# A quarter of the gathers by target moved from the attention loop into setup and node features

## The chip, the cores and the metric

The kernel runs on one core of a Trainium2 chip. The metric is the time of one execution on the device, in microseconds; lower is better. The core has five engines: PE (TensorE, matmuls), DVE (VectorE, elementwise work, reductions and scans), ACT (ScalarE, functions and copies), POOL (GpSimd) and SP (SyncE, which here only issues DMAs). All gathers and scatters by index are indirect DMAs that POOL issues, one instruction for 128 rows.

## The reference, cut to what matters

A graph with 100,000 nodes of 16 features and 50,000 edges, sorted by target, goes through four graph layers, each with a residual and a layer norm before it:

```python
edge_index = jnp.stack([src, dst])
h = jnp.maximum(_layernorm(x, axis=-1), 0.0)
x = x + _L0_gnn_ref(h, edge_attr_16, ...)      # attention over the edges of a target
h = jnp.maximum(_layernorm(x, axis=-1), 0.0)
x = x + _L1_gnn_ref(h, src, dst, edge_weight)  # messages summed at the source
h = jnp.maximum(_layernorm(x, axis=-1), 0.0)
x = x + _L2_gnn_ref(h, edge_attr_8, ...)       # an edge network
h = jnp.maximum(_layernorm(x, axis=-1), 0.0)
x = x + _L3_gnn_ref(h, edge_index, ...)        # three GCN layers and three dense ones
```

In the first layer each edge makes two 16 x 16 matrices of its 16 attributes, one for the attention's exponent and one for the message; both are multiplied with the source's features h[src], and a softmax runs over the edges with one target. In the second layer a message of an edge needs the rows of both its ends, x[src] and x[dst].

## The kernel before, in words

Edges are padded to 392 tiles of 128 (ET), nodes to 784 tiles. The program is a row of stages with a barrier of all engines between two of them: setup, node features, attention, message sum, edge layer, three GCN stages and a last stage over the nodes. Each stage is a block in which every engine has its own program, written out in order; semaphores tie the engines together. No scheduler moves anything: what stands first in an engine's program is issued first.

Setup (`setup`, L262) loads the targets in three shifts, marks the first and last edge of each target, counts, and fills the table of attention's node rows (a0) with zeros by DMAs on ACT's queue. It ends with a round trip of the counts through DRAM (L304 to L306, L326 to L329, L377). Node features (`features`, L381) go through the 784 node tiles in 14 steps of 56: load x, a layer norm and ReLU on DVE, and a store of x and h side by side into the table xh. POOL has no work in these two stages.

Attention (`attention`, L446) runs over 98 chunks of C = 4 edge tiles, two chunks per turn of a hardware loop, with double buffers. For a chunk, POOL issues twelve indirect DMAs:

- `gather_sources` (L560): four gathers of rows of xh by source, for the chunk two ahead;
- `gather_targets` (L569): four gathers of rows of x by target. Attention does not use them: SP writes them to the DRAM table xd (`keep_targets`, L527), from which the message sum reads them later (L800);
- `scatter` (L578): four scatters of finished rows into a0, for the chunk two behind.

POOL's order in a step is targets of chunk c, scatter of chunk c - 2, sources of chunk c + 2. ACT's `place_sources` (L646) spreads the source rows of chunk c + 1 ahead of the exponentials of chunk c (L656). PE turns them (`spread`, L604), multiplies the edge attributes with the weights (`project`, L613) and sums the inputs of finished chunks (L622). DVE multiplies (L725), runs a scan for the maximum (L730), subtracts (L732 to L738), forms the ratios of the chunk before (L706), and after the exponentials the products and the scans for the denominator and the numerator (L744, L745, L748). SP loads the indices and the edge data ahead and stores what was gathered.

Of the kernel before, what the change touches and what calls it, by code (L numbers as in the profile page):

```python
# [21 lines left out]
I32 = mybir.dt.int32  # L22

P = 128
D = 16
# [9 lines left out]
A0W = D + 2  # L35
FW = D + D + 2 * D + 4 * D
FAR = 1 << 20
PEN = -1.0e30
# [222 lines left out]

def setup(core, io, d, lanes, m):  # L262

# [18 lines left out]
    max_turned, from_turned, bare_turned, cnt_turned = sem("max_turned"), sem("from_turned"), sem("bare_turned"), sem("cnt_turned")  # L282
    pen_in, cnt_in, rows_out, cnt_back = sem("pen_in"), sem("cnt_in"), sem("rows_out"), sem("cnt_back")
    window = lambda k: io["dst_ext"][k:k + EP].rearrange("(p t) -> p t", p=P)
    loads = ((m["ident"][:], io["ident"]), (pos_b[:], io["pos_b"]), (pos1_s[:], io["pos1_s"]),
# [8 lines left out]

    with ctx, nc.Block() as block:
        @block.sync
        def _(sp):
            for dst, src in loads:
                sp.dma_start(dst, src).then_inc(loaded, DMA)

            sp.wait_ge(pen_in, 1)
            sp.dma_start(d["pen"].rearrange("(p t) -> p t", p=P), pen[:]).then_inc(rows_out, DMA)
            sp.wait_ge(cnt_in, 1)
            sp.dma_start(d["cnt"].rearrange("(p t) -> p t", p=P), cnt[:]).then_inc(rows_out, DMA)  # L304
            sp.wait_ge(rows_out, 2 * DMA)
            sp.dma_start(cnt_rows[:], d["cnt"].rearrange("(f q p) -> q f p", f=4, p=P)).then_inc(cnt_back, DMA)  # L306
# [73 lines left out]

def features(core, io, d):  # L381

# [6 lines left out]
    x_in, row_out = [sem(f"ft_x_in{k}") for k in range(2)], [sem(f"ft_row_out{k}") for k in range(2)]  # L389
    inv_in, x_read, x_copied, var_in, root_in, row_in, own = (sem(f"ft_{n}") for n in ("inv_in", "x_read", "x_copied", "var_in", "root_in", "row_in", "own"))  # L390
    blk = lambda ap: ap.rearrange("(p t) w -> p t w", p=P)
    LOOP = NT // GN // 2
    with ctx, nc.Block() as block:
        @block.sync
        def _(sp):
# [50 lines left out]
def attention(core, io, d, m):  # L446
# [23 lines left out]
    xs_idx, xs_rows = sb("att_xsi", [P, 2, C], I32), sb("att_xsr", [P, 2, C, 2 * D])  # L470
    xd_idx, xd_rows = sb("att_xdi", [P, 2, C], I32), sb("att_xdr", [P, 2, C, D])
    p_hb, p_w = [ps(f"p_hb{u}", [P, W]) for u in range(2)], [ps(f"p_w{u}", [P, 2, W]) for u in range(2)]
# [32 lines left out]
    with ctx, nc.Block() as block:  # L505
        @block.sync
        def _(sp):
# [4 lines left out]
            def loads(c, i, k):  # L512
                since(sp, xd_got[k], i * (C * DMA))
                sp.dma_start(xd_idx[:, k, :], at_b[:, cols(c * C, C)]).then_inc(xdi_in[k], DMA)
                since(sp, w_out, 2 * c - 2)
# [11 lines left out]
            def keep_targets(c, i, k):  # L527
                sp.wait_ge(xd_got[k], (i + 1) * (C * DMA))
                sp.dma_start(xd[:, cols(c * C, C), :], xd_rows[:, k]).then_inc(xd_kept[k], DMA)

# [22 lines left out]
        def _(pool):  # L553
# [10 lines left out]
            def gather_targets(c, i, k):  # L564
                pool.wait_ge(xdi_in[k], (i + 1) * DMA)
                since(pool, xd_kept[k], i * DMA)
                settle(core, pool)
                for t in range(C):
                    nc.gpsimd.indirect_dma_start(  # L569
                        out=xd_rows[:, k, t, :], out_offset=None, in_=io["x"][:, :],  # L570
                        in_offset=bass.IndirectOffsetOnAxis(ap=xd_idx[:, k, t:t + 1], axis=0)).then_inc(xd_got[k], DMA)
# [1287 lines left out]
def gnn(nc, io, out):  # L1859
# [6 lines left out]
    with ExitStack() as top:  # L1866
# [5 lines left out]
        lanes = Lanes(nc, sb, m["ident"])  # L1872
        setup(core, io, d, lanes, m)
        core.end_stage()
        features(core, io, d)
        core.end_stage()
        attention(core, io, d, m)
# [90 lines left out]
```

## Time and profile before

| | us |
|---|---|
| median of 3 runs (6217.71 to 6233.73) | 6228.9 |
| the profiled execution | 6227.99 |
| its span | 6226.2 |
| setup, to the first load of features | 0 to 32.8 |
| node features, to the first load of attention | 32.8 to 132.7 |
| attention, to the first load of the message sum | 132.7 to 1916.5 |
| POOL busy in the whole span | 4533.0 (73%) |
| DVE busy in the whole span | 3963.1 (64%) |

The granted clock of TensorE is full in every slice. The busy shares of the whole span are means over stages with different limits; for this change the stretch of attention, and setup and features before it, are to be read apart. In the rows below, a line such as L569 is that of the kernel before, "idle before" is the time that the engine stood still ahead of the instruction, and the name behind the arrow is what ended that time; "issue" means that the profile shows no wait there. SPq, ACTq and POOLq are DMA issues of these engines.

### The profile page before, as it was taken

To read this page: it belongs to the slowest core of one execution; us is meant where nothing else is said; L and a number is where in the kernel's file an instruction comes from. 1 tells how busy PE (TensorE), PEld (TensorE's weight loads), DVE (VectorE), ACT (ScalarE), POOL (GpSimd) and SP (SyncE) were. 2 spreads that over 40 slices of the span, in tenths; PEclk is the share of its full clock that TensorE was granted. 3 is DMA by queue.
4 is the path that set the end of the run, shared out by engine and by line. 5 is a ranking of instruction groups with operands and counts; after the bars stand their busy time and mean duration, and the time that the engine had idled before them with its cause. 6 is when DMAs were issued, how large, how long until landed. Compare 5 with 4: busy or idle time off the path is not lost. (4 is left out here: it accounts for less than half of the span.)

```text
span 6226.2 us, 55884 instructions
## 1 busy us (share of the span) xinstructions
PE 2870.9 (46%) x11892; PEld 1764.9 (28%) x11892; DVE 3963.1 (64%) x7151; ACT 1389.0 (22%) x3014; POOL 4533.0 (73%) x4040
## 2 busy tenths in 40 slices
PE   0766667667661110101017781001233345539998
PEld 0444444444441010101015550000111122224444
DVE  7988888888887555555537774554444333238886
ACT  1443343343341000000000000100111111115555
POOL 0777777777776888888867766776767577778883
PEclk9999999999999999999999999999999999999999
DMA  5222222222222222222210102222222122245552
GB/s 220 64 53 52 49 53 52 49 53 52 49 53 55 36 28 35 28 35 28 35 8 16 17 16 27 36 31 26 35 36 36 25 36 36 38 125 153 160 150 84
DMA packets 443730, 337.73 MB, mean 54 GB/s; under 512 B 291024, under 2 KB 397761, under 8 KB 443039
## 3 DMA queue, kind: packets, MB, share of 16 engines
q0 software_dynamic: 178432, 81.58, 13.0%
q1 hardware_dynamic: 211192, 232.33, 11.7%
q10 hardware_dynamic: 54054, 23.29, 1.3%
q14 instruction: 38, 0.30, 0.0%
q8 instruction: 14, 0.23, 0.0%
HBM read 190.56 MB, written 152.56 MB: 55 GB/s over the span
## 5 line engine op out<-in xcount | busy, mean ns | idle before, releaser
L613 PE MATMUL p_w<-att_ef,att_w 17*128 17x512 f32 x784 | 704.2, 1075 | 382.9 <-DMA att_ef<-in_ef_t 249.0
L827 POOL DMA_INDIRECT l_nodes<-ms_total,ms_to x392 | 615.3, 1570 | 133.2 <-issue 121.5
L560 POOL DMA_INDIRECT att_xsr<-x_and_h,att_xsi x392 | 429.2, 1095 | 266.0 <-DMA att_xsi<-in_src_s 147.1
L578 POOL DMA_INDIRECT att_nodes<-att_rows,att_end x392 | 491.6, 1254 | 127.1 <-issue 125.4
L858 PE MATMUL p_ms<-one_only,ms_same_before 128*128 128x49 bf16 x392 | 85.5, 218 | 1073.7 <-DVE ms_same_before L947 1073.7
L569 POOL DMA_INDIRECT att_xdr<-in_x,att_xdi x392 | 477.3, 1218 | 119.5 <-issue 119.2
L1254 POOL DMA_INDIRECT g_rows<-t3a_rows,g_idx x392 | 398.4, 1016 | 175.9 <-issue 121.2
L1612 POOL DMA_INDIRECT final_nodes<-fs_rows,end_f x392 | 419.3, 1070 | 119.5 <-issue 119.5
L812 POOL DMA_INDIRECT ms_a<-att_nodes,ms_idx x392 | 401.9, 1025 | 138.1 <-issue 104.6
L1254 POOL DMA_INDIRECT g_rows<-t3b_rows,g_idx x392 | 402.4, 1027 | 135.9 <-issue 125.5
L1254 POOL DMA_INDIRECT gf_rows<-t_rows,gf_idx x392 | 390.2, 995 | 133.8 <-issue 124.9
L1023 POOL DMA_INDIRECT el_rows<-l_nodes,el_idx x392 | 377.7, 964 | 139.1 <-issue 123.5
L1369 DVE TENSOR_TENSOR g_a<-g_rows,y 128x224 f32<-128x224 f32 (+1 forms) x56 | 40.7, 726 | 645.1 <-DMA g_rows<-t3b_rows,g_idx 380.1
L613 PEld LDWEIGHTS p_w<-att_ef,att_w 17*128 17x128 f32 x784 | 243.2, 325 | 702.1 <-DVE att_mxv L725 354.2
L1060 PE MATMUL p_el_w<-el_edge_w,el_ea 9*128 9x256 f32 x784 | 354.5, 640 | 110.6 <-DVE el_prod L1102 110.6
L858 PEld LDWEIGHTS p_ms<-one_only,ms_same_before 128*128 128x128 bf16 x392 | 46.3, 118 | 1081.1 <-DVE ms_same_before L947 1081.1
L622 PEld LDWEIGHTS p_att_out<-att_sel,att_ratio 128*128 128x128 f32 x1568 | 346.4, 333 | 15.5 <-issue 11.7
L622 PE MATMUL p_att_out<-att_sel,att_ratio 128*128 128x16 f32 x1568 | 336.8, 365 | 15.3 <-DVE att_ratio L706 15.3
L646 ACT COPY att_hs<-att_xsr 128x256 f32<-128x256 f32 x392 | 129.3, 400 | 853.1 <-DMA att_xsr<-x_and_h,att_xsi 851.6
L604 PE MATMUL p_hb<-ident,att_hs 128*128 128x128 f32 x784 | 192.9, 427 | 260.8 <-ACT att_hs L646 260.7
L1060 PEld LDWEIGHTS p_el_w<-el_edge_w,el_ea 9*128 9x128 f32 x784 | 251.1, 328 | 203.5 <-DVE el_prod L1102 130.1
L725 DVE TENSOR_TENSOR att_mxv<-p_w,att_hb 128x1024 f32<-128x1024 f32 x196 | 236.9, 1220 | 55.0 <-DVE att_num L748 37.4
(335 smaller groups left out, 7842.9 us busy)
## 6 DMA issues: line engine op xcount, KB each, us to landing
final_nodes<-att_zeros SPq DMA_DIRECT2D x98, 512.0 KB, 2.7
ng_f<-final_nodes SPq DMA_DIRECT2D x56, 896.0 KB, 6.4
ms_srow<-in_src_rows SPq DMA_DIRECT2D x28, 896.0 KB
x_and_h<-ft_row ACTq DMA_DIRECT2D x14, 896.0 KB, 3.6
att_pen<-pen_row SPq DMA_DIRECT2D x98, 128.0 KB, 3.2
t3c_rows<-g_row SPq DMA_DIRECT2D x28, 448.0 KB
fs_rows<-t3c_rows POOLq DMA_DIRECT2D x28, 448.0 KB, 5.6
ft_x<-in_x SPq DMA_DIRECT2D x14, 448.0 KB
```

The lines of the kernel that those rows point to most:

```text
L560: nc.gpsimd.indirect_dma_start(out=xs_rows[:, k, t, :], out_offset=None, in_=d["xh"][:, :], in_offset=bass.IndirectOffsetOnAxis(ap=xs_idx[ ...
L569: nc.gpsimd.indirect_dma_start(out=xd_rows[:, k, t, :], out_offset=None, in_=io["x"][:, :], in_offset=bass.IndirectOffsetOnAxis(ap=xd_idx[ ...
L578: nc.gpsimd.indirect_dma_start(out=d["a0"][:, :], out_offset=bass.IndirectOffsetOnAxis(ap=end_idx[:, k, t:t + 1], axis=0), in_=rows[:, k, ...
L613: mm = nc.tensor.matmul(p_w[u][:, q, :], weights[:, (2 * q + u) * P:(2 * q + u + 1) * P], ef[:, k, :], start=True, stop=True)
L622: mm = nc.tensor.matmul(p_out[:, t, :], ratio[:, u, t * P:(t + 1) * P], sel[:], start=(u == 0), stop=(u == 1))
L725: tt(mxv[:, u, 1:3], p_w[u][:], hb[:, u:u + 1].to_broadcast([P, 2, W]), ALU.mult).then_inc(x_done, 1)
L812: nc.gpsimd.indirect_dma_start(out=a0r[:, k, t, :], out_offset=None, in_=d["a0"][:, :], in_offset=bass.IndirectOffsetOnAxis(ap=idx[:, k, t ...
L827: nc.gpsimd.indirect_dma_start(out=d["a1"][:, :], out_offset=bass.IndirectOffsetOnAxis(ap=to_idx[:, g, t:t + 1], axis=0), in_=total[:, g, ...
L1023: nc.gpsimd.indirect_dma_start(out=rows[:, k, t, :], out_offset=None, in_=d["a1"][:, :], in_offset=bass.IndirectOffsetOnAxis(ap=idx[:, k, ...
L1060: mm = nc.tensor.matmul(p_w[(k * NW + q) % 3][:, j * D * D:(j + 1) * D * D], ea[:, k, 2 * q + j, :], edge_w[:], start=True, stop=True)
L1254: nc.gpsimd.indirect_dma_start(out=rows[:, k, t, :], out_offset=None, in_=table[:, :], in_offset=bass.IndirectOffsetOnAxis(ap=idx[:, k, t: ...
L1612: nc.gpsimd.indirect_dma_start(out=d["f"][:, :], out_offset=bass.IndirectOffsetOnAxis(ap=m["end_f"][:, e * G + t:e * G + t + 1], axis=0), ...
```

## The change

Of the 392 gathers by target, the first 98 of each partition's run of tiles (EARLY) leave the attention loop. A new function issues them on POOL, 20 in setup and 78 in features, into one SBUF buffer of 98 tiles; at the end of features POOL stores that buffer to the first 98 tiles of xd in one DMA. Their indices come by one more load at the head of SP's program in setup. In attention each of the 98 chunks gathers XT = 3 tiles by target instead of four, from tile EARLY on. Sources and scatters stay at four a chunk.

```diff
+XC = 4
+XT = 3
+EARLY = ET - ET // XC * XT
+EARLY_SETUP = 20
...
+def gather_early_targets(nc, pool, io, early, first, last, idx_in, idx_seen, got):
+    pool.wait_ge(idx_in, idx_seen)
+    for t in range(first, last):
+        nc.gpsimd.indirect_dma_start(
+            out=early["rows"][:, t, :], out_offset=None, in_=io["x"][:, :],
+            in_offset=bass.IndirectOffsetOnAxis(ap=early["idx"][:, t:t + 1], axis=0)).then_inc(got, DMA)
+    pool.wait_ge(got, (last - first) * DMA)
...
     with ctx, nc.Block() as block:
+        @block.gpsimd
+        def _(pool):
+            gather_early_targets(nc, pool, io, early, 0, EARLY_SETUP, targets_in, DMA, targets_got)
+
         @block.sync
         def _(sp):
+            sp.dma_start(early["idx"][:], window(1)[:, 0:EARLY]).then_inc(targets_in, DMA)
             for dst, src in loads:
                 sp.dma_start(dst, src).then_inc(loaded, DMA)
...
+        @block.gpsimd
+        def _(pool):
+            pool.sem_inc(targets_told, 1)
+            gather_early_targets(nc, pool, io, early, EARLY_SETUP, EARLY, targets_told, 1, targets_got)
+            pool.dma_start(blk(d["xd"])[:, 0:EARLY, :], early["rows"][:]).then_inc(targets_kept, DMA)
+            pool.wait_ge(targets_kept, DMA)
...
-                since(sp, xd_got[k], i * (C * DMA))
-                sp.dma_start(xd_idx[:, k, :], at_b[:, cols(c * C, C)]).then_inc(xdi_in[k], DMA)
+                since(sp, xd_got[k], i * (XT * DMA))
+                sp.dma_start(xd_idx[:, k, :], at_b[:, cols(EARLY + c * XT, XT)]).then_inc(xdi_in[k], DMA)
...
-                sp.wait_ge(xd_got[k], (i + 1) * (C * DMA))
-                sp.dma_start(xd[:, cols(c * C, C), :], xd_rows[:, k]).then_inc(xd_kept[k], DMA)
+                sp.wait_ge(xd_got[k], (i + 1) * (XT * DMA))
+                sp.dma_start(xd[:, cols(EARLY + c * XT, XT), :], xd_rows[:, k]).then_inc(xd_kept[k], DMA)
...
-                for t in range(C):
+                for t in range(XT):
                     nc.gpsimd.indirect_dma_start(
                         out=xd_rows[:, k, t, :], out_offset=None, in_=io["x"][:, :],
```

POOL's program from its start to attention's first gathers, before (att_xsr are rows by source, att_xdr rows by target):

```order
L249 ISA x2
L552 UNCONDITIONAL_BRANCH
L560 DMA att_xsr<-x_and_h,att_xsi 128x32 x8
L569 DMA att_xdr<-in_x,att_xdi 128x16 x4
L560 DMA att_xsr<-x_and_h,att_xsi 128x32 x4
```

The same stretch of POOL's program now, with the early gathers at L270 and their store at L419:

```order
L311 UNCONDITIONAL_BRANCH
L270 DMA early_rows<-in_x,early_idx 128x16 x20
L310 UNCONDITIONAL_BRANCH
L253 ISA
L415 UNCONDITIONAL_BRANCH
L270 DMA early_rows<-in_x,early_idx 128x16 x78
L419 DMA xd_rows<-early_rows 128x1568
L414 UNCONDITIONAL_BRANCH
L253 ISA
L580 UNCONDITIONAL_BRANCH
L588 DMA att_xsr<-x_and_h,att_xsi 128x32 x8
L597 DMA att_xdr<-in_x,att_xdi 128x16 x3
```

POOL, which went through both stages with nothing but their barriers, now issues 20 gathers in the first, 78 and a store in the second.

One chunk of POOL in the attention loop, before (att_nodes is the table that is scattered to):

```order
L569 DMA att_xdr<-in_x,att_xdi 128x16 x4
L574 ISA
L575 ISA
L578 DMA att_nodes<-att_rows,att_end 100352x18 x4
L555 ISA
L83 REGISTER_ALU
L560 DMA att_xsr<-x_and_h,att_xsi 128x32 x4
```

And the same chunk now:

```order
L597 DMA att_xdr<-in_x,att_xdi 128x16 x3
L602 ISA
L603 ISA
L606 DMA att_nodes<-att_rows,att_end 100352x18 x4
L583 ISA
L87 REGISTER_ALU
L588 DMA att_xsr<-x_and_h,att_xsi 128x32 x4
```

One of twelve indirect DMAs is gone; order and waits are as before.

## Rows read from the trace of the kernel before

**Rows 1.** Stretches (setup, features, attention): length, each engine's busy us, clock, DMA share, GB/s

```profile
0.00:32.80 32.80, 2.59 (x10) 1.59 (x10) 17.09 (x30) 0.00 (x0) 0.21 (x4) 1.00 0.71 280
32.80:132.70 99.90, 0.00 (x0) 0.00 (x0) 85.77 (x98) 17.93 (x31) 0.00 (x0) 1.00 0.52 193
300.00:1700.00 1400.00, 966.45 (x2500) 591.13 (x2500) 1223.71 (x1407) 545.50 (x1171) 1114.36 (x938) 1.00 0.22 51
```

**Rows 2.** Waits, 300 to 1700 us: who for whom, us in total, times, longest

```profile
DVE att_part L744 <- ACT att_ab L656: 141.4, 77, 3.5
...
POOL att_xdr L569 <- issue: 95.1, 312, 0.3
...
DVE att_mxv L725 <- DVE att_num L748: 31.0, 78, 0.6
```

**Rows 3.** Groups by line, 300 to 1700 us: busy us, mean ns, idle before

```profile
L578 POOL DMA_INDIRECT att_nodes<-att_rows,att_end x314 | 392.7, 1251 | 95.7 <-issue 95.7
L569 POOL DMA_INDIRECT att_xdr<-in_x,att_xdi x312 | 382.8, 1227 | 95.1 <-issue 95.1
L560 POOL DMA_INDIRECT att_xsr<-x_and_h,att_xsi x312 | 340.8, 1092 | 95.1 <-issue 95.1
...
L738 DVE TENSOR_TENSOR att_arg<-att_mxv,att_top 128x1024 f32<-128x1024 f32 x78 | 94.8, 1216 | 0.0
```

**Rows 4.** Order of time in attention: start us, length us, instruction, idle before

```profile
1011.59 1.22 DVE L738 TENSOR_TENSOR att_arg<-att_mxv,att_top 128x1024 f32<-128x1024 f32 x1
1011.66 1.97 POOL L569 DMA_INDIRECT att_xdr<-in_x,att_xdi  x1 [0.30 <-issue]
...
1021.25 1.22 DVE L725 TENSOR_TENSOR att_mxv<-p_w,att_hb 128x1024 f32<-128x1024 f32 x1 [0.20 <-DVE att_num L748]
...
1022.16 0.97 POOL L578 DMA_INDIRECT att_nodes<-att_rows,att_end  x1 [0.30 <-issue]
...
1028.54 1.96 POOL L560 DMA_INDIRECT att_xsr<-x_and_h,att_xsi  x1 [0.31 <-issue]
...
1031.91 1.32 ACT L646 COPY att_hs<-att_xsr 128x256 f32<-128x256 f32 x4 [10.43 <-DMA att_xsr<-x_and_h,att_xsi]
```

**Rows 5.** Order of time on POOL: its two stops early in attention

```profile
162.47 1.27 POOL L560 DMA_INDIRECT att_xsr<-x_and_h,att_xsi  x1 [12.36 <-DMA att_xsi<-in_src_s]
...
189.86 1.00 POOL L578 DMA_INDIRECT att_nodes<-att_rows,att_end  x1 [5.16 <-issue]
```

**Rows 6.** Order of time at the start and the end of setup

```profile
0.76 0.40 SPq L299 DMA_DIRECT2D ident<-in_ident  x1
...
31.28 0.57 DVE L377 COPY cntpos_s<-p_cnt 128x392 f32<-128x392 f32 x1 [11.32 <-PE p_cnt L328]
32.83 0.83 SPq L401 DMA_DIRECT2D ft_x<-in_x  x2
```

**Rows 7.** Order of time from the end of features into attention

```profile
128.19 0.34 ACTq L415 DMA_DIRECT2D x_and_h<-ft_row  x1
132.68 0.81 SPq L510 DMA_DIRECT2D att_xsi<-in_src_s  x2
...
134.24 6.03 DVE L708 MEMSET att_zeros<- 128x7168 f32 x1 [6.28 <-issue]
...
135.18 1.14 POOL L560 DMA_INDIRECT att_xsr<-x_and_h,att_xsi  x1 [134.72 <-DMA att_xsi<-in_src_s]
136.62 0.97 POOL L560 DMA_INDIRECT att_xsr<-x_and_h,att_xsi  x1 [0.31 <-issue]
```

**Rows 8.** Order of time on POOL: a plain store's issue, late in the program

```profile
5483.94 1.08 POOL L1601 DMA_DIRECT2D fs_rows<-t3c_rows  x1
```

**Rows 9.** The page's DMA issues: KB each, median us from issue to landing

```profile
x_and_h<-ft_row ACTq DMA_DIRECT2D x14, 896.0 KB, 3.6
...
fs_rows<-t3c_rows POOLq DMA_DIRECT2D x28, 448.0 KB, 5.6
```

**Rows 10.** Groups by line of DVE in features

```profile
L170 DVE TENSOR_TENSOR ft_sq<-ft_xc 128x896 f32<-128x896 f32 x14 | 15.3, 1092 | 0.5
```

More of the change, by code:

```diff
@@ L259, in stage, with setup @@
     return ctx, sb, ps
-def setup(core, io, d, lanes, m):
+def gather_early_targets(nc, pool, io, early, first, last, idx_in, idx_seen, got):
[5 more added lines that the diff above has]
+    pool.wait_ge(got, (last - first) * DMA)
+def setup(core, io, d, lanes, m, early):
     nc, sem = core.nc, core.sem
@@ L283, in setup @@
     pen_in, cnt_in, rows_out, cnt_back = sem("pen_in"), sem("cnt_in"), sem("rows_out"), sem("cnt_back")
+    targets_in, targets_got = sem("targets_in"), sem("targets_got")
     window = lambda k: io["dst_ext"][k:k + EP].rearrange("(p t) -> p t", p=P)
@@ L378, in _, with features @@
             st.wait()
-def features(core, io, d):
+def features(core, io, d, early):
     nc, sem = core.nc, core.sem
@@ L390, in features @@
     inv_in, x_read, x_copied, var_in, root_in, row_in, own = (sem(f"ft_{n}") for n in ("inv_in", "x_read", "x_copied", "var_in", "root_in", "row_in", "own"))
+    targets_got, targets_kept, targets_told = sem("ft_targets_got"), sem("ft_targets_kept"), sem("ft_targets_told")
     blk = lambda ap: ap.rearrange("(p t) w -> p t w", p=P)
@@ L470, in attention @@
     xs_idx, xs_rows = sb("att_xsi", [P, 2, C], I32), sb("att_xsr", [P, 2, C, 2 * D])
-    xd_idx, xd_rows = sb("att_xdi", [P, 2, C], I32), sb("att_xdr", [P, 2, C, D])
+    xd_idx, xd_rows = sb("att_xdi", [P, 2, XT], I32), sb("att_xdr", [P, 2, XT, D])
     p_hb, p_w = [ps(f"p_hb{u}", [P, W]) for u in range(2)], [ps(f"p_w{u}", [P, 2, W]) for u in range(2)]
@@ L1872, in gnn @@
         lanes = Lanes(nc, sb, m["ident"])
[L1873 to L1876, printed above, removed]
+        with ExitStack() as begin:
+            early = dict(rows=sb("early_rows", [P, EARLY, D], ctx=begin), idx=sb("early_idx", [P, EARLY], I32, ctx=begin))
+            setup(core, io, d, lanes, m, early)
+            core.end_stage()
+            features(core, io, d, early)
+            core.end_stage()
         attention(core, io, d, m)
```

## The prediction, made before the changed kernel ran

> **What bounds the kernel now.** I cut the span by stage first. In the stretch of the attention loop GpSimd is busy for 1114 of 1400 us and VectorE for 1224; in setup and in the node features GpSimd does nothing [rows 1]. A share alone says that VectorE is the fuller engine, so the waits come next: VectorE waits 141 us for ScalarE's exponentials (L744 behind L656) and 31 us for its own scan, while GpSimd waits for nobody; before every gather or scatter it has a gap of 0.3 us put down to "issue" [rows 2]. The groups of GpSimd's instructions close the account: 392.7 + 382.8 + 340.8 us busy and 95.7 + 95.1 + 95.1 us of gaps are 1402 us in a window of 1400 [rows 3]. GpSimd is the bound of attention, by a chain of its own instructions with no slack. VectorE's wait is the echo of it: ScalarE's place_sources (L646) stands ahead of the exponentials in ScalarE's order, and it sat idle 10.43 us until the source rows landed [rows 4].
>
> The window holds 312 target gathers, four to a chunk, so 78 chunks: 1400 / 78 = 17.95 us each, twelve indirect DMAs of 1402 / 938 = 1.495 us with their gap.
>
> One thing more is to be seen in the order of time. A gather lasts 0.95 to 0.97 us when it begins under L725 of VectorE, and 1.96 to 1.97 when it begins under L738 [rows 4]: it ends 0.8 us after L738 does. L738 subtracts one SBUF tile from another; L725 multiplies a PSUM tile by an SBUF tile. So part of a gather's mean is collision with VectorE: 1.495 - 1.25 = 0.245 us on average, 1.25 being 0.95 and the gap.
>
> **Attention: one gather of twelve goes.** Each of the 98 chunks loses one L569. Of the three first chunks the gather is worth nothing: GpSimd stood 12.36 us for source indices and 5.16 us for the first rows to scatter, until 189.86 us [rows 5]. That leaves 95. What one is worth has two ends. If the collisions of a chunk stay and only the bare gather goes, 1.25 us: 119 us. If VectorE becomes the bound, a chunk can fall to VectorE's own work, 1223.71 / 78 = 15.69, and its wait for its own scan, 31.0 / 78 = 0.40, so 16.09 us: 1.86 us a chunk, 177 us. Between them stands the row of the group that is cut, (382.8 + 95.1) / 312 = 1.53 us, and I take it because it is the mean of this very instruction at this place in the loop: 95 x 1.53 = 145 us, a chunk of 16.42 us. What is late next is VectorE, 0.33 us behind; PE's wait for att_ef and ScalarE's wait for the scans stay beneath. On SP nothing goes: it issues as many DMAs, smaller by a quarter, and waits for three landings instead of four.
>
> **Setup: 20 gathers.** The index load is put ahead of SP's eight loads and moves all of them by the 0.4 us that an issue takes [rows 6]; VectorE's chain, which ends setup at 31.85 us, moves with it. From the issue of an index load to the first gather behind it passed 135.18 - 132.68 = 2.5 us [rows 7], so the first early gather starts at 3.3 us and twenty bare ones end at 28.3. VectorE works 17.09 us in setup, 6 of them a memset [rows 1]; the memset of attention, of the same shape, let the gathers beside it pass at 0.97 us [rows 7]. The other 11 us may catch nine gathers at the 0.28 us by which L569's row stands over a bare one: 30.8. The last one lands 1.4 us later (1030.50 to 1031.91 in [rows 4]), at 32.2, with setup's own end at 32.3. Cost: 0.5 us. If every one were caught as by L738 (2.27 us with its gap), setup would end at 50 us: 18 us.
>
> **Features: 78 gathers and a store.** The stage runs from 32.83 to 132.68 us [rows 6, 7], VectorE busy for 85.77 of 99.90 us [rows 1], 86% as in attention (87%), with three of seven operations of the kind that L738 is. I price the gathers beside it as in attention: from 33.3 to 128.7 us they fit 62 at 1.53; VectorE then has done, and the last 16 are bare: 20 us more, 148.7. One landing of 1.4, an issue of 1.08 [rows 8] and a landing of about 6 for the store (5.6 for 448 KB in [rows 9]; this one is 128 x 98 x 64 bytes, 784 KB) bring it to 157.2. Then 0.6 us to the next stage, as between the landing of the last x_and_h (128.53 + 3.6) and 132.68 [rows 7, 9]. Attention starts at 157.8 instead of 132.68: 25 us with the 0.5 of setup. The cover is too short: VectorE's 95 us of features hide as much of the gathers, and neither the last 16 of them nor the store. Ends: all 78 bare give 8 us; every gather beside VectorE at 2.27 gives 42 + 36 bare ones and 50 us.
>
> **The sum.** The profiled execution took 6228.0 us, with a span of 6226.2; the median of the three runs is 6228.9, 0.9 above it. 6228 - 145 + 25 = 6108 us.
>
> A rule that speaks against such a move: GpSimd's gathers are put beside a VectorE that had the stage to itself. In the rows the gather is the loser: L738, 1024 columns, takes 1216 ns in attention [rows 3], and L170, 896 columns, takes 1092 in features with GpSimd idle [rows 10]; 124 ns for 128 columns is 0.97 ns each and leaves the same fixed 0.22 us in both, so VectorE pays nothing visible. The Trainium skill (SBUF — State Buffer, "Who interferes with whom") says that a VectorE instruction with two SBUF inputs and a GpSimd instruction that reads SBUF exclude each other, and that whichever was issued first keeps the other out for its whole length. Its first half agrees with 1.97 beside 0.97; by its second half VectorE could lose too, which is the third rival's case.
>
> **Rivals.** First, VectorE becomes the bound: 16.09 us a chunk, 6228 - 177 + 25 = 6076. For it: VectorE is only 0.33 us away, and GpSimd may run ahead of VectorE by more than a chunk, to a phase with fewer collisions. Against it: collisions grow with the share of time that VectorE works.
>
> Second, on the other side, the collisions take the gather's place. VectorE's work per chunk stays and the chunk shrinks, so more gathers begin under an operation like L738. The point from which it decides is a chunk of 17.95 - 25 / 95 = 17.69 us: then eleven DMAs take 1.608 each and a gather's mean collision is 0.36 instead of 0.245 us. With a chunk as long as before the time is 6228 + 25 = 6253. For it: a collision costs a whole 1.0 us, and gathers fall into step with VectorE. Against it: if collisions grow only as the density of VectorE's work, by 17.95 / 16.6, they become 0.265 and the chunk 16.67, which is 6228 - 122 + 25 = 6131. Half of the way, at 17.2, it is 6182.
>
> Third, VectorE loses to gathers in features: 62 waits of 0.95 us are 59 us, attention starts at 192 us, and the time is 6228 - 145 + 59 = 6142. Against it: the lengths of L738 and L170 above.
>
> **How the numbers follow.** The forecast, GpSimd still the bound at 16.2 to 16.7 us a chunk, has 0.52, with its own range of 6059 (177 and 8) to 6159 (119 and 50); VectorE as the bound 0.22; collisions that take back up to two thirds of the gain 0.13; VectorE losing in features 0.06; collisions that take all of it 0.05; anything else 0.02. The range for 8 in 10 takes in the first two rivals up to the half-way case: 6062 to 6178. This kernel's measurement can tell 0.3% (19 us) from no change: faster 0.93, within it 0.03, slower 0.04.
>
> **What would show it.** Right: attention's first index load issued near 158 us; L597 three times a chunk, 16.4 us from chunk to chunk, GpSimd's waits still "issue" alone, VectorE's wait for the exponentials down from 1.8 us a chunk to about 0.3; early gathers in features near 1.2 us beside VectorE, 0.95 after it. Wrong: GpSimd waiting for hs or rows (VectorE is the bound), a mean of L588, L597 and L606 above 1.25 us (collisions), the operations of L163, L170 and L430 longer than 1.09 us (VectorE loses), or setup ending after 35 us.

## The result and the profile after

The changed kernel takes 6174.64 us (median of 4 runs, 6172.05 to 6180.31) beside 6229.69 us for the kernel before, run in turn with it (6217.71 to 6233.73): a ratio of 0.9919, 95% interval 0.9904 to 0.9933. It is faster by 55 us where 121 were forecast; 6175 lies inside the range, near its slow end. The gain is not a fixed one: in a later session the changed kernel took 6186.27 us and the kernel before 6181.03, a ratio of 1.0007 (0.9997 to 1.0016). The experiments below show one mechanism behind both results.

Where the 53 us between the two profiled spans (6226.2 and 6173.2) went, by the first load of each stage:

| stretch | before | after | difference | forecast |
|---|---|---|---|---|
| start to attention's first load | 132.68 | 157.63 | +25.0 | +25 |
| attention, to the message sum's first load | 1786.2 | 1716.9 | -69.4 | -145 |
| the rest | 4307.3 | 4298.7 | -8.6 | 0 |

The miss is attention. First three stretches of the kernel after, which hold most of setup, of features and of attention (columns as in [rows 1]):

```profile
0.00:40.00 40.00, 2.59 (x10) 1.58 (x10) 18.66 (x32) 2.73 (x3) 23.92 (x28) 1.00 0.70 259
40.00:160.00 120.00, 0.00 (x0) 0.00 (x0) 85.25 (x98) 16.46 (x29) 83.02 (x77) 1.00 0.49 165
330.00:1700.00 1370.00, 986.71 (x2556) 603.90 (x2554) 1244.26 (x1433) 557.46 (x1195) 1103.34 (x876) 1.00 0.23 53
```

GpSimd's groups in attention (330 to 1700 us, as [rows 3]):

```profile
L606 POOL DMA_INDIRECT att_nodes<-att_rows,att_end x318 | 449.8, 1415 | 96.9 <-issue 96.9
L597 POOL DMA_INDIRECT att_xdr<-in_x,att_xdi x240 | 327.7, 1365 | 73.2 <-issue 73.2
L588 POOL DMA_INDIRECT att_xsr<-x_and_h,att_xsi x318 | 326.8, 1028 | 96.9 <-issue 96.9
```

And two of VectorE's waits in the same stretch (as [rows 2]):

```profile
DVE att_part L772 <- ACT att_ab L684: 87.7, 77, 1.7
...
DVE att_mxv L753 <- DVE att_num L776: 31.6, 79, 0.6
```

Eleven DMAs a chunk and still no idle time on GpSimd: 1103.34 us busy and 267 of gaps in 1370. But each DMA became longer: 1103.34 / 876 = 1.26 us where it was 1114.36 / 938 = 1.19 [rows 1]. The scatters went from 1251 to 1415 ns and the target gathers from 1227 to 1365 [rows 3]. A chunk, from one L766 to the next, takes 17.22 us on average; forecast was 16.42. VectorE still waits 87.7 us for the exponentials, 1.1 a chunk, where 0.3 was forecast.

The order of time over one chunk of after (start us, length us, instruction, idle before) shows why:

```profile
993.78 1.25 DVE L776 TENSOR_TENSOR_SCAN att_num<-att_ab,att_num,att_part 128x512 f32<-128x512 f32 x1
993.83 1.99 POOL L606 DMA_INDIRECT att_nodes<-att_rows,att_end  x1 [0.30 <-issue]
...
996.12 0.97 POOL L606 DMA_INDIRECT att_nodes<-att_rows,att_end  x1 [0.30 <-issue]
...
997.39 0.99 POOL L588 DMA_INDIRECT att_xsr<-x_and_h,att_xsi  x1 [0.30 <-issue]
...
1001.63 0.99 POOL L588 DMA_INDIRECT att_xsr<-x_and_h,att_xsi  x1 [0.30 <-issue]
...
1002.85 1.22 DVE L766 TENSOR_TENSOR att_arg<-att_mxv,att_top 128x1024 f32<-128x1024 f32 x1
1002.93 1.96 POOL L597 DMA_INDIRECT att_xdr<-in_x,att_xdi  x1 [0.30 <-issue]
...
1004.07 1.32 ACT L674 COPY att_hs<-att_xsr 128x256 f32<-128x256 f32 x4 [8.60 <-DMA att_xsr<-x_and_h,att_xsi]
...
1005.30 2.00 ACT L684 ACTIVATE att_ab<-att_arg 128x1024 f32<-128x1024 f32 x2
...
1006.38 0.69 DVE L772 TENSOR_TENSOR att_part<-att_mxv,att_ab 128x512 f32<-128x512 f32 x1 [1.11 <-ACT att_ab L684]
...
1011.15 1.25 DVE L776 TENSOR_TENSOR_SCAN att_num<-att_ab,att_num,att_part 128x512 f32<-128x512 f32 x1
1011.20 1.98 POOL L606 DMA_INDIRECT att_nodes<-att_rows,att_end  x1 [0.30 <-issue]
```

This is a ring through three engines, and each step in it waits for the one before. VectorE's last scan (L776) ends at 995.03 and lets go the scatter that began under it, which ends at 995.82: 0.79 us. Behind it on GpSimd stand one scatter and four source gathers, to 1002.62: 6.80. Their landing, ScalarE's place_sources (L674) and its exponentials (L684), which stand behind L674 in ScalarE's order, last until L772 begins at 1006.38: 3.76. VectorE then goes through two halves of L772, L773 and L776 to 1012.40: 6.02. That is 17.37 us for this chunk. Measured so over 79 chunks the means are 0.78 + 6.61 + 3.80 + 6.03 = 17.22 us; in each of them it was the third scatter that the scan held. That four pieces put end to end make up a whole chunk is so by construction; that each of them waits for the one before is what the rows show, and what the experiments put to the test. The target gathers (L597) do not stand in the ring. They run beside its second half, while ScalarE and VectorE work.

So GpSimd's "no idle time" was misread. Part of the busy time of a DMA is waiting: the 1.99 us of the scatter at 993.83 are the 0.97 of the one at 996.12 and 1.02 in which VectorE holds it. An engine can be busy all the time because others hold it.

The loop does not begin in the ring. Behind the very first chunk of attention, 6 chunks in before and 8 in after last 15.8 to 16.2 us, which is VectorE's own work; then the ring closes.

### The profile page after: what moved, and what is told of

Read it like the earlier page. It is cut to its first block and busy times, and to the rows that moved or that the text cites. A ratio compares the mean times of both kernels' runs of the same rounds, so it can differ in the third digit from the quotient of the medians.

```text
span 6173.2 us, 55936 instructions
## 1 busy us (share of the span) xinstructions
PE 2871.7 (47%) x11892; PEld 1765.0 (29%) x11892; DVE 3961.3 (64%) x7151; ACT 1389.2 (23%) x3014; POOL 4586.0 (74%) x4041
## 5 line engine op out<-in xcount | busy, mean ns | idle before, releaser
L606 POOL DMA_INDIRECT att_nodes<-att_rows,att_end x392 | 552.3, 1409 | 130.1 <-issue 118.6
L588 POOL DMA_INDIRECT att_xsr<-x_and_h,att_xsi x392 | 408.2, 1041 | 145.2 <-issue 118.8
L597 POOL DMA_INDIRECT att_xdr<-in_x,att_xdi x294 | 394.4, 1342 | 89.6 <-issue 89.6
L674 ACT COPY att_hs<-att_xsr 128x256 f32<-128x256 f32 x392 | 129.3, 400 | 781.0 <-DMA att_xsr<-x_and_h,att_xsi 780.3
```

Of the source, the lines that this page charges most:

```text
L588: nc.gpsimd.indirect_dma_start(out=xs_rows[:, k, t, :], out_offset=None, in_=d["xh"][:, :], in_offset=bass.IndirectOffsetOnAxis(ap=xs_idx[ ...
L597: nc.gpsimd.indirect_dma_start(out=xd_rows[:, k, t, :], out_offset=None, in_=io["x"][:, :], in_offset=bass.IndirectOffsetOnAxis(ap=xd_idx[ ...
L606: nc.gpsimd.indirect_dma_start(out=d["a0"][:, :], out_offset=bass.IndirectOffsetOnAxis(ap=end_idx[:, k, t:t + 1], axis=0), in_=rows[:, k, ...
```

## The experiments

Six sessions; the kernel before ran in each, and its median was 6230, 6182, 6181, 6189, 6211 and 6180 us. The ratios below are to the before of the same session. A chunk is the mean over the 75 to 86 chunks between 330 and 1700 us.

**The two parts apart.** early_only keeps the early gathers and lets attention gather all four tiles again; three_only has three gathers a chunk and no early ones (a plain copy of x stands in place of their rows, so its later sums are others).

```diff
 early_only (against after; in four places)
-                for t in range(XT):
+                for t in range(C):
 three_only (against after; no gather_early_targets, no index load)
+            sp.dma_start(blk(d["xd"])[:, 0:EARLY, :], blk(io["x"])[:, 0:EARLY, :]).then_inc(targets_kept, DMA)
```

> The early index load, the 98 early gathers and their store as in the changed kernel, but attention gathers all four tiles by target in each chunk as before. It prices the first half of the change alone. If the two halves are independent, attention starts near 157.6 us as in the changed kernel, lasts as long as before (1786 us from its first load to the message sum's first index load, 17.95 us a chunk) and the time is 6229 + 25 = 6254 us. If the longer chunk of the changed kernel comes from what the early gathers leave behind (addresses, semaphores, a queue), the mean of attention's indirect DMAs rises here too, from 1.19 to about 1.26 us, and the time goes past 6300.

> Three gathers by target in a chunk as in the changed kernel, no early gathers: the first 98 tiles of each partition's targets are not gathered; a plain copy of x stands in their place in DRAM, so the later stages sum over other rows. It prices the second half alone. If the halves are independent: attention starts at 132.7 us, a chunk takes 17.1 us, attention lasts 1717 us and the time is 6229 - 70 = 6159, near 6150 if the 5 us that the message sum was shorter by in the changed kernel's profile belong to the change. If the early work spoils the loop, a chunk falls to the 16.4 us of the prediction and the time to 6085.

early_only took 6204.88 us, 1.0035 (1.0022 to 1.0047), or +22.5 us: the price of the early gathers is as forecast. three_only took 6161.07, 0.9964 (0.9949 to 0.9978): -21 us, far from the -70 expected. A chunk was 17.45 us with four target gathers and 17.28 with three. In that session the removed gather was worth 0.17 us a chunk, and the gain of 55 was not reproduced.

**VectorE without its hold on GpSimd.** Each operation of VectorE in attention with two SBUF inputs takes one of them from a constant in PSUM; attention's own sums are left out.

```diff
+    flat_one = ps("p_flat", [P, W])
-                    scan(den[:, u, k], ab[:, u, 0], ab[:, u, 1], den[:, u, 1 - k, W - 1:W],
-                         ALU.mult, ALU.add).then_inc(den_in, 1)
+                    scan(den[:, u, k], ab[:, u, 0], flat_one[:], den[:, u, 1 - k, W - 1:W],
+                         ALU.mult, ALU.subtract).then_inc(den_in, 1)
 ... and so for ratio, the maximum scan, pen, arg, part and num
```

> The same edit on the kernel before, with four gathers by target (the attention's sums are not computed). Theory of collisions: twelve bare indirect DMAs take 12 x 1.26 = 15.1 us, less than VectorE's 16.1, so VectorE is the bound here too, a chunk falls from 17.95 to about 16.1 us, and the time to 6229 - 98 x 1.85 = 6048 us; removing a gather would then be worth nothing in attention. Rival, the DMA side: the mean stays at 1.19 us, a chunk at 17.95, the time at 6229.

> The changed kernel, but each VectorE operation of attention that has two inputs in SBUF takes one of them from a constant tile in a spare PSUM bank; shapes and order stay, the values are others (the attention's sums are not computed). Theory of collisions: an indirect DMA that begins under an operation with two SBUF inputs waits for its end, so now every one takes 0.95 to 0.97 us, eleven of them 13.9 us with their gaps, GpSimd begins to wait for others, VectorE's 16.1 us become the bound and the time falls by about 98 x 1.0 = 100 us, to 6070 to 6080. Rival, the DMA side: the mean of 1.26 us comes from the DMA queues, VectorE's operands don't matter, and the means of L588, L597 and L606 and the time stay within 10 us of the changed kernel's.

psum_before took 6042.03 us and psum_after 6060.63 (one run each). psum_after's groups of GpSimd, with their idle time in the last columns (300 to 1700 us):

```profile
L607 POOL DMA_INDIRECT att_nodes<-att_rows,att_end x352 | 346.6, 985 | 277.9 <-ACT att_rows L700 178.4 <-issue 99.6
L589 POOL DMA_INDIRECT att_xsr<-x_and_h,att_xsi x353 | 339.6, 962 | 107.5 <-issue 107.5
L598 POOL DMA_INDIRECT att_xdr<-in_x,att_xdi x264 | 249.0, 943 | 80.5 <-issue 79.3 <-ACT att_end L697 1.2
```

No group of DMAs shows a hold any more: 985, 962 and 943 ns. A chunk is 15.9 us in both, VectorE has no wait for the exponentials, and GpSimd now has 178 us of idle time for rows to scatter. VectorE is the bound, and the change as a whole costs 18.6 us, since only its early gathers are left of it. The hold comes from VectorE operations with two SBUF inputs, as the prediction took it to. The Trainium skill (SBUF — State Buffer, "Who interferes with whom") says that a VectorE instruction with at most one SBUF input, outside its two-port modes, does not contend with GpSimd, and the 943 to 985 ns agree.

**The same two kernels again.**

> The changed kernel as it is, beside the kernel before on one chip. In the job of the last four runs the kernel before took 6182 us, not 6230, and the half with three gathers alone gained only 21 us on it. Theory of collisions, with a pattern that each chip settles into: the changed kernel again takes 17.1 to 17.4 us a chunk and 6170 to 6185 us, while the kernel before lies anywhere from 6175 to 6235, so the ratio here is between 0.99 and 1.00. Rival, a change worth a fixed 55 us: the ratio is 0.991 again whatever the kernel before takes.

> The kernel before, profiled on this chip. If it takes 6182 us again: every stage but attention as long as in the first profile, a chunk of 17.4 to 17.5 us instead of 17.95, with the same bare gather of 0.95 us and the same lengths of VectorE's operations, and the difference in how many gathers begin under VectorE's operations. Rival, a chip that is faster in everything: the bare gather, the operations and the other stages are shorter by 0.8% each.

after_again took 6186.27 us and before 6181.03 (1.0007); before_again was one profiled run of 6186.05. The chunk of after hardly moved (17.28, was 17.22); that of before fell from 17.9 to 17.47. What had changed is seen in the order of time of before_again, the end of one chunk and two chunks behind it:

```profile
999.92 1.25 DVE L748 TENSOR_TENSOR_SCAN att_num<-att_ab,att_num,att_part 128x512 f32<-128x512 f32 x1
999.99 1.99 POOL L578 DMA_INDIRECT att_nodes<-att_rows,att_end  x1 [0.31 <-issue]
...
1002.28 0.97 POOL L578 DMA_INDIRECT att_nodes<-att_rows,att_end  x1 [0.30 <-issue]
...
1003.56 0.97 POOL L578 DMA_INDIRECT att_nodes<-att_rows,att_end  x1 [0.30 <-issue]
...
1008.60 1.22 DVE L738 TENSOR_TENSOR att_arg<-att_mxv,att_top 128x1024 f32<-128x1024 f32 x1
1008.66 1.97 POOL L560 DMA_INDIRECT att_xsr<-x_and_h,att_xsi  x1 [0.30 <-issue]
...
1012.25 1.32 ACT L646 COPY att_hs<-att_xsr 128x256 f32<-128x256 f32 x4 [10.63 <-DMA att_xsr<-x_and_h,att_xsi]
...
1014.56 0.69 DVE L744 TENSOR_TENSOR att_part<-att_mxv,att_ab 128x512 f32<-128x512 f32 x1 [3.54 <-ACT att_ab L656]
...
1028.39 1.22 DVE L738 TENSOR_TENSOR att_arg<-att_mxv,att_top 128x1024 f32<-128x1024 f32 x1
1028.46 1.97 POOL L569 DMA_INDIRECT att_xdr<-in_x,att_xdi  x1 [0.30 <-issue]
...
1032.05 0.69 DVE L744 TENSOR_TENSOR att_part<-att_mxv,att_ab 128x512 f32<-128x512 f32 x1 [1.24 <-ACT att_ab L656]
```

L738 always holds one gather. Where that is the last source gather (L560), it is one in the ring: its rows land 1.0 us later, VectorE waits 3.54 us for the exponentials, and 19.8 us pass to the next L738. Where it is the first target gather (L569), beside the ring, VectorE waits 1.24. The first lines show where a long chunk begins: the last scan had held the second scatter of four, not the third, so that two scatters and not one stand behind it. It was so ahead of every long chunk (23 of 23 in before, 5 of 5 in before_again) and of no other. One DMA more in the ring, 1.25 us, and the hold of 1.0 us make up the 2.2 us by which a long chunk is longer. Counted between 330 and 1700 us, by the gather that L738 held (one chunk lasts to the next L738):

| kernel | a target gather held | the last source gather held |
|---|---|---|
| before | 53 of 17.26 us | 23 of 19.43 us |
| before_again | 73 of 17.32 | 5 of 19.69 |
| after | 80 of 17.22 | none |
| after_again | 80 of 17.28 | none |

So the removed gather shortened the ordinary chunk by 0.04 us, and took the long ones away. With one DMA fewer ahead of the scatters, GpSimd reached the third one under the last scan in all 79 chunks of after. In the first session that was 23 x (19.43 - 17.26) = 50 us in the 76 chunks counted, and 28 long chunks or 62 us in the whole of attention; in the second 5 long chunks, 12 us, less than the early gathers cost.

**The phase moved by a tenth of a microsecond.** phase_minus and minus_after (on before and on after) put half of the last place_sources copy behind the first of the two exponentials; phase_plus puts a copy of one column ahead of both.

```diff
 phase_minus, minus_after
-                for t in range(C):
...
+                for t in range(C - 1):
...
+                half_source(k, 0)
...
+                    half_source(at(1)[2], 1).then_inc(hs_in, 1)
 phase_plus
+                nc.scalar.copy(stay[:, 0:1], m["cntpos_s"][:, 0, 1:2])
```

> The kernel before, but the last half of ScalarE's last copy of the source rows stands behind the first exponentials instead of ahead of them: about 0.13 us earlier exponentials against the landing of the source rows, no work more or less but one instruction's fixed part. On the two chips where the kernel before took 6182 us, source rows landed 1.56 us after the end of their gather and 9 or 10 of 76 chunks took over 17.9 us; on the first chip they landed after 1.47 us, 45 of 76 chunks were that long, and it took 6230. Theory, that this phase between GpSimd and VectorE picks the pattern of collisions: on a chip with 1.56 us this edit moves VectorE to where the first chip has it or past it: the long chunks become many, or another pattern comes, and the time moves by 20 us or more, most likely up to some 6230, though ScalarE is idle for half of the time. Rival, that the chips differ by something else: the time stays within 10 us of the kernel before.

> The kernel before with one copy of a single column (0.2 us) on ScalarE between the source rows' copies and the exponentials: the phase moves the other way, by 0.1 to 0.2 us. Theory of the phase: another pattern of collisions again, few or no chunks over 17.9 us if the long ones come from a phase that is too early, 6165 to 6182 us; or a worse pattern, over 6200. Rival, that a late VectorE costs only what it is late: at most 98 x 0.2 = 20 us more, since VectorE waits for ScalarE in every chunk, and the collisions by line stay.

> The changed kernel in its own order with the half copy behind the first exponentials, as in the run that made the kernel before slower by 52 us. On the chip with the early landing (1.47 us) the changed kernel took 17.2 us a chunk, on one with 1.56 us 17.3. Theory: its pattern does not hang on this phase as the other's does; 17.1 to 17.4 us a chunk, 6165 to 6195 us, and so the change is worth 55 us where source rows land early and nothing where they land late. Rival: it is thrown as well, 17.9 us or more, 6240.

The waits of VectorE for the exponentials (us in total, times, longest), phase_minus and then phase_plus:

```profile
DVE att_part L752 <- ACT att_ab L661: 151.3, 76, 3.4
```

```profile
DVE att_part L746 <- ACT att_ab L657: 100.1, 77, 1.4
```

Exponentials that come earlier make before slower: phase_minus took 6240.55 us, 1.0087 (1.0068 to 1.0106), with 29 long chunks of 75. With exponentials a little later (phase_plus, 6180.10, one run) none of 78 is long, and no wait is above 1.4 us. From the end of the last source gather to L744 the medians are 3.75 us in phase_minus, 3.78 in the first before, 3.86 in before_again and 3.95 in phase_plus; the long chunks are 29, 23, 5 and 0. So 0.2 us of phase decide how many there are. (The 45 chunks in the expectation are counted from source gather to source gather, where each long chunk lengthens two.) Kernels with three gathers have no such step, and their chunk follows the ring one for one: 17.10, 17.22 and 17.28 us at means of 3.69 (minus_after, 6164.56, one run), 3.80 (after) and 3.87 (after_again). minus_after is the control for phase_minus: the same move of a half copy makes the kernel with three gathers no slower.

**One gather out of the ring, one from beside it.** Both kernels have eleven DMAs a chunk. three_sources is before without the fourth source gather (the fourth tile keeps older rows, so its sums are others); three_targets is three_only again.

```diff
 three_sources (against before; the waits on xs_got count three)
-                for t in range(C):
+                for t in range(C if is_first(i) else XT):
                     nc.gpsimd.indirect_dma_start(
                         out=xs_rows[:, k, t, :], out_offset=None, in_=d["xh"][:, :],
```

> The kernel before, with three of the four source gathers left out of none but the fourth: each chunk from the third on gathers three source tiles and four target tiles, the fourth tile keeping older rows (so the sums of that tile are others). Eleven indirect DMAs a chunk, as in the changed kernel, but another one is gone. Ring theory: the length of a chunk is set by a ring through two engines: the end of VectorE's last scan, the scatter that it holds (0.78 to 0.90 us), one scatter and four source gathers (5 x 1.25 and 0.25 of collisions, 6.5 to 6.7 in all), the landing with ScalarE's work (3.8 to 3.9), VectorE's six operations to the next last scan (6.03); 17.2 to 17.4 us, and the target gathers lie beside it. Without one source gather the ring is 16.0 to 16.15, which is VectorE's own floor of 16.05 to 16.1: a chunk of 16.05 to 16.3 us and 105 to 170 us less than before. The rival, GpSimd as the bound with half of the removed gather eaten by collisions, makes no difference between a source and a target gather: 17.1 to 17.3 us and 15 to 60 us less, as the control.

> The control beside it, a repetition of three_only: the kernel before with three of the four target gathers in each chunk and a plain copy in place of the early gathers (so those rows of xd are not the gathered ones). Eleven indirect DMAs a chunk too. Ring theory: the target gathers lie beside the ring, so a chunk stays at 17.2 to 17.3 us; what goes is only the long chunks of before (19.4 us), as many as this job shows: 15 to 60 us less than before. The rival expects the same here.

three_sources took 6056.53 us, 0.9803 (0.9786 to 0.9819): 124 us less, a chunk of 16.07. three_targets took 6162.48, 0.9973 (0.9964 to 0.9983): 18 us less, a chunk of 17.28. The groups of three_sources (300 to 1700 us):

```profile
L569 POOL DMA_INDIRECT att_xdr<-in_x,att_xdi x348 | 462.2, 1328 | 106.1 <-issue 93.3 <-DMA xd_rows<-att_xdr 12.8
L578 POOL DMA_INDIRECT att_nodes<-att_rows,att_end x349 | 382.9, 1097 | 106.4 <-issue 106.4
L560 POOL DMA_INDIRECT att_xsr<-x_and_h,att_xsi x261 | 264.5, 1013 | 79.5 <-issue 79.5
```

GpSimd has as many DMAs here as in three_targets, and no idle time in either; which gather is missing makes the difference of 106 us. The rival, collisions that eat half of any removed gather, expected the same of both and falls. In three_sources VectorE has no wait for the exponentials left: VectorE's own work is the bound, so 124 us may be less than the ring alone gave back.

**Shorter holds, another order.** scans_psum moves one input of the sum scans into PSUM (p_decay; the two banks of the spread sources become one to make room); tsa gathers targets, then sources, and scatters last.

```diff
 scans_psum_before, scans_psum_after
-                nc.scalar.activation(ab[:, u], arg[:, u], ACT.Exp).then_inc(exp_done, 1)
+                nc.scalar.activation(ab[:, u], arg[:, u, 1], ACT.Exp)
+                nc.scalar.activation(p_decay[u][:], arg[:, u, 0], ACT.Exp).then_inc(exp_done, 1)
 order_tsa, tsa_after (on after), tsa_before (on before)
-                if at(-2):
-                    scatter(*at(-2))
                 if at(2):
                     gather_sources(*at(2))
+                if at(-2):
+                    scatter(*at(-2))
```

> The kernel before, but ScalarE writes the decay factor (the exponential of the first half of the argument) to PSUM, so the four scans for denominator and numerator, 5.0 us of VectorE's work in a chunk, have one input in SBUF; PE's two banks for the spread sources become one to make room. Nothing is left out. Theory of collisions: no gather is stretched by L745 or L748 any more, 1.0 us of 2.8 a chunk; the others fall in another pattern; a chunk comes to 16.1 to 17.0 us and the time to 6060 to 6140. Rival, VectorE's L738 and the source gathers lock the loop and the other collisions only fill the rest: a chunk stays at 17.4 or more, 6180 or more.

> The same edit on the changed kernel; nothing is left out. Theory of collisions: eleven indirect DMAs with few collisions take 13.9 us and some 1.5 us of them, under VectorE's 16.1, so a chunk is at VectorE's bound and the time is that of the last run's kernel or up to 25 us more, as the early gathers then only lengthen features: 6070 to 6130. Rival as for the last run: a chunk stays above 17 us, 6165 or more.

> The changed kernel with GpSimd's order in a step turned: targets, sources, scatters, where it was targets, scatters, sources. The same eleven instructions and waits. Theory of the phase: VectorE's exponentials hang on the last source gather, so other gathers now meet L738, L745 and L748; the sum of collisions changes, and a chunk comes to anywhere from 16.1 to 17.8 us, with a move of 20 us or more from the 6186 of the changed kernel. Rival, that eleven gathers beside this much VectorE work collide as often in any order: a chunk stays at 17.1 to 17.4 and the time within 15 us of 6186.

> The kernel before, twelve indirect DMAs a chunk, with GpSimd's order turned to targets, sources, scatters, and nothing else. Open is what the removed gather was worth once the pattern of collisions is out of the way. If the prediction's step for it (1.25 to 1.86 us a chunk) holds without the lock: twelve DMAs with 2.2 us of collisions are 15.1 + 2.2 = 17.3 us a chunk, and the time 6160 to 6185, so that the removed gather brings 100 us with this order. If the turned order alone takes VectorE out of GpSimd's reach: a chunk of 16.1 to 16.5 us and 6045 to 6085 us, as good as the changed kernel with that order without any early gather.

> The kernel of the run with the turned order (changed kernel; targets, sources, scatters), timed against the kernel before in the same job as the last kernel: 6070 to 6080 us, a ratio near 0.982, a chunk of 16.05 us, VectorE without a wait for the exponentials. If that one look was an accident of its chip, it is at 6150 or more here.

| kernel | us | ratio (95%) | chunk |
|---|---|---|---|
| scans_psum_before | 6113.22 | 0.9887 (0.9870 to 0.9903) | 16.70 |
| scans_psum_after | 6073.82 | 0.9820 (0.9804 to 0.9837) | 15.99 |
| order_tsa (one run) | 6076.33 | | 16.05 |
| tsa_after | 6073.47 | 0.9774 (0.9758 to 0.9790) | 16.05 |
| tsa_before | 6197.84 | 0.9975 (0.9964 to 0.9987) | 17.76 |

tsa_after's stretch from 300 to 1700 us (columns as in [rows 1]), and a wait each of ScalarE and of VectorE:

```profile
300.00:1700.00 1400.00, 1074.65 (x2795) 660.57 (x2794) 1362.21 (x1571) 647.81 (x1308) 1108.67 (x957) 1.00 0.24 56
```

```profile
ACT att_hs L674 <- ACT att_rows L699: 74.2, 85, 1.0
DVE att_mxv L753 <- DVE att_num L776: 34.8, 87, 0.6
```

1362.21 + 34.8 = 1397 of 1400 us: VectorE is the bound, at 16.05 us a chunk. ScalarE waits no more for the source rows: L674 begins 4.7 us (mean) after the end of the last source gather, of which their landing takes 1.5 in the other runs. The ring is open there. With twelve DMAs the same order does not get free: chunks of 19.7 and 15.8 us alternate, and in the long ones VectorE waits 3.4 us for the exponentials. So here the removed gather is worth 17.76 - 16.05 = 1.71 us a chunk, 146 us in the whole of attention, and the change 124 us, what the prediction had thought of the change by itself. The order is part of what a gather is worth.

**A faster kernel.** best is scans_psum_after with the last 20 early gathers and the store moved from features into GpSimd's prologue and end of attention; best_tsa has these moves with the turned order instead of p_decay.

```diff
+EARLY_FEATURES = 78
...
+                if isinstance(at(0)[0], int) and at(0)[0] == 0:
+                    rest(EARLY_FEATURES, EARLY - 8)
```

> The changed kernel with the scans' decay factor in PSUM as in the earlier run (6074 us, ratio 0.982), and with the last 20 of the early gathers moved from the end of features to GpSimd's two stops at the start of attention, their store to its end; nothing is left out. Features no longer end behind GpSimd: attention starts at 135 us instead of 157, the 20 gathers cost 5 to 10 us where they are, and the time is 6050 to 6065 us, a ratio of 0.977 to 0.981. If the stops at the start are not real cover, or the pattern of collisions in the loop changes, 6075 or more.

> The changed kernel with the turned order, and with the last 20 early gathers in GpSimd's stops at the start of attention and their store at its end; the scans' factor is in SBUF again. Attention starts near 135 us, a chunk takes 16.05 us, the time is 6050 to 6060, no worse than with the factor in PSUM (6056), since VectorE is the bound in both. If the 20 gathers at the start throw the loop into the locked pattern, a chunk is above 17 us and the time above 6140.

best took 6056.22 us (6054.32 to 6060.13), 0.9794 (0.9776 to 0.9812): faster than both kernels of this case, with attention from 135.29 us on and a chunk of 15.97. best_tsa took 6162.17, 0.9916 (0.9899 to 0.9932), not the gain expected: its chunk was 17.20 us with VectorE waiting 1.1 a chunk, in a ring of the same length that tsa_after escapes (behind its first chunk, 12 are VectorE's own 15.8 to 16.3). Steady work alone does not decide which of the two the loop falls into; its start does as well. Why this start leads into the ring was not found.

## Why the prediction was right or wrong

**GpSimd bounds attention by a chain with no slack.** This step failed. The rows were right: no wait but "issue", and a window filled to the microsecond [rows 2, 3]. But the prediction itself had found that 0.245 us of a DMA's 1.495 are hold by VectorE, and then counted held time as GpSimd's own work. A chain that waits inside its instructions shows no idle time. The wait that told the truth was VectorE's 141 us for the exponentials [rows 2], dismissed as an echo: it is one side of the ring.

**A gather is worth 1.53 us a chunk.** This term of the sum was mis-sized, by the reading above: all three prices (1.25, 1.53, 1.86) took the gather to be on the path. Measured: 0.04 us between ordinary chunks, 0.7 in the first session with the long chunks, and 69 us of attention for the 145 forecast. A source gather, in the ring, gave 124 us.

**The collision rival.** Its half-way case (17.2 us a chunk, 6182 us) is close to what came, though the range, said to take it in, ends at 6178; its sign was seen, a mean of 1.26 us above the 1.25 named; and what it had in its favour, gathers in step with VectorE, is in the traces. As the cause it falls: in three_sources, with eleven DMAs as well, collisions took back nothing of the removed gather. They fill whatever room the ring leaves to GpSimd. That the measured time lies in the range is luck to that extent: the forecast itself, GpSimd still the bound at 16.2 to 16.7 us a chunk, did not come.

**VectorE's floor of 16.09 us.** Right, where it is VectorE that bounds the loop: 16.05 in tsa_after, 16.07 in three_sources. The change itself does not get there.

**Setup: 0.5 us.** It was 2.08 us. Setup and features of after, in order of time:

```profile
2.99 1.13 POOL L270 DMA_INDIRECT early_rows<-in_x,early_idx  x1 [2.53 <-DMA early_idx<-in_dst_ext]
...
28.13 0.94 POOL L270 DMA_INDIRECT early_rows<-in_x,early_idx  x1 [0.30 <-issue]
29.91 0.38 SPq L326 DMA_DIRECT2D cnt_rows<-cnt_row  x1
33.32 0.57 DVE L397 COPY cntpos_s<-p_cnt 128x392 f32<-128x392 f32 x1 [12.75 <-PE p_cnt L348]
34.91 0.83 SPq L429 DMA_DIRECT2D ft_x<-in_x  x2
...
144.00 0.94 POOL L270 DMA_INDIRECT early_rows<-in_x,early_idx  x1 [0.30 <-issue]
146.56 0.59 POOL L419 DMA_DIRECT2D xd_rows<-early_rows  x1 [1.62 <-DMA early_rows<-in_x,early_idx]
157.63 0.82 SPq L538 DMA_DIRECT2D att_xsi<-in_src_s  x2
```

The gathers were done at 29.07 us, earlier than the 30.8 forecast, and did not end setup. The counts' way through DRAM did: cnt_rows is issued at 29.91 us (27.71 before), and VectorE's last copy of setup starts at 33.32 where it was 31.28 [rows 6]. The prediction had moved VectorE's chain by an issue only. That chain came 0.62 us late (the counts' store is issued at 19.94 us, 19.32 before); the rest, 1.6 us, passed between this store and cnt_rows, 9.97 us where it was 8.39, and the way back from cnt_rows to VectorE was no longer. Twenty gathers now run beside that store; that they are the reason was not tried by itself.

**Features: attention starts at 157.8 us.** It started at 157.63, but by errors that cancel, which is luck. Gathers beside VectorE were cheaper than in attention (33 to 131 us):

```profile
L270 POOL DMA_INDIRECT early_rows<-in_x,early_idx x67 | 75.4, 1126 | 26.7 <-issue 20.1 <-PEq L414 6.6
```

1.126 us and a gap of 0.30 make 1.43 (forecast 1.53), so the last one ended at 144.94 instead of 148.7; and from the issue of the store to the next stage passed 11.07 us, where 7.7 were put down. early_only, at +22.5 us, bears out the sum.

**VectorE does not lose to the gathers.** Right, but not by the prediction's argument: a line through the lengths of two operations fits any two, and no gather is running when L766 or L738 begins. What shows it is L763, of the same shape as L766: 81 of 81 times in after (300 to 1700 us) it began under a running gather, and took 1217 ns as L766 did; L174 of features took 1101 ns (L170 1092, [rows 10]). The Trainium skill (SBUF — State Buffer, "Who interferes with whom") says that issue order decides which side blocks; no run here shows VectorE kept out.

**Not forecast:** the stages behind attention are 8.6 us shorter in this pair of profiles. It is not shown to come from the change: in before_again and after_again the difference is 1.5 us, and over all profiles this stretch takes 4296 to 4308 us, 4301 in tsa_before, which has no early gathers.

## What to carry to other kernels

An engine without idle time is the bound only if its instructions do not wait inside: compare their mean with the bare length, and ask which engine holds them. If that engine in turn waits for the first one's results, follow the waits round until they close, add up the ring, and remove work that stands in it; here a gather beside it was worth 0.04 us in an ordinary chunk, of its 1.25, however busy its engine. And a loop whose engines hold each other in step can change its time by nearly 1% at a shift of 0.1 us, so a gain is measured in more than one session before it is believed.

## What the runs showed of the hardware

- Of the gathers and scatters that began under a VectorE operation with two SBUF inputs, 610 of 627 in before and 608 of 625 in after (300 to 1700 us) ended 0.74 to 0.94 us behind it, whatever was left of the operation, and took 0.94 to 2.00 us in all. The others began in the operation's first 0.05 us and took 0.94 to 1.01. With one input in PSUM (psum_after) the three groups took 0.94 to 0.99 on average.
- A VectorE operation that began under a running gather or scatter was not longer for it: in after the scan L776 took 1254 ns then, and 1257 where none was running.
- From the end of the last source gather to ScalarE's copy of its rows passed 1.47 us in the session where before took 6230 us, 1.48 to 1.50 where it took 6211, and 1.54 to 1.56 in those of 6180 to 6189 (medians of the profiles). The sessions of 6189 and 6211 were on one chip. What sets it was not found; phase_minus and phase_plus show that a shift of this size is enough for the difference.
